# Writing out the loop over four batches on all five engines of a cross-attention and experts kernel

**Profile.** The page is one execution under the profiler, slowest core; times in us unless marked ns, Lnnn a source line. Parts: engine busy times, 40 slices in busy tenths (PEclk is TensorE's granted clock), DMA queues, the critical chain, the costliest instruction groups (busy, mean ns, idle before and its releaser), DMA issues. The chain is left out here.

```text
span 1412.1 us, 18718 instructions
## 1 busy us (share of the span) xinstructions
PE 1378.8 (98%) x6448; PEld 1126.1 (80%) x6448; DVE 943.9 (67%) x1470; ACT 723.4 (51%) x893; POOL 134.9 (10%) x96
## 2 busy tenths in 40 slices
PE   7999999999999999999899999999999999999998
PEld 5889877777996777789777777997777777888887
DVE  6237778765767778467688774777778665665554
ACT  4333565667335665754456667445665752233332
POOL 4130000102100010111001001200010000000000
PEclk9999999999999999999999999999999999999999
DMA  6720001002300000131001002301000235121211
GB/s 218 227 101 20 12 1 34 24 1 79 98 13 1 24 12 23 43 103 32 14 2 34 12 13 79 98 4 54 24 12 23 68 110 167 61 67 45 67 45 60
DMA packets 50096, 74.96 MB, mean 53 GB/s; under 512 B 8240, under 2 KB 30512, under 8 KB 50000
## 3 DMA queue, kind: packets, MB, share of 16 engines
q1 hardware_dynamic: 44112, 51.71, 11.8%
q0 software_dynamic: 5888, 22.03, 4.9%
HBM read 56.75 MB, written 16.84 MB: 52 GB/s over the span
## 5 line engine op out<-in xcount | busy, mean ns | idle before, releaser
L788 DVE TENSOR_TENSOR work<-banks,work 128x1024 fp32r<-128x1024 f32 (+3 forms) x248 | 294.2, 1186 | 158.0 <-ACT banks L722 155.7
L721 ACT ACTIVATE work<-banks 128x1024 fp32r<-128x1024 f32 (+3 forms) x248 | 247.2, 997 | 286.4 <-PE banks L909 278.3
L768 DVE TENSOR_REDUCE a_m_part<-banks 128x1 f32<-128x384 f32 (+1 forms) x640 | 329.7, 539 | 72.3 <-PE banks L883 62.2
L917 PE MATMUL banks<-work,values_hi 128*97 128x512 f32 (+1 forms) x960 | 303.2, 397 | 0.0
L722 ACT ACTIVATE banks<-banks 128x1024 f32<-128x1024 f32 (+3 forms) x248 | 246.0, 992 | 0.0
L883 PE MATMUL banks<-a_kt_hi,a_q_hi 96*128 96x384 f32 (+1 forms) x640 | 203.2, 346 | 3.5 <-DVE a_m_part L768 3.3
L907 PE MATMUL banks<-a_q_hi,a_kt_hi 97*128 97x512 f32 (+1 forms) x480 | 191.6, 399 | 8.2 <-DVE work L788 7.6
L908 PE MATMUL banks<-a_q_lo,a_kt_hi 96*128 96x512 f32 (+1 forms) x480 | 190.9, 398 | 0.0
L909 PE MATMUL banks<-a_q_hi,a_kt_lo 96*128 96x512 f32 (+1 forms) x480 | 189.7, 395 | 0.0
L917 PE MATMUL banks<-work,values_lo 128*97 128x512 f32 (+1 forms) x480 | 189.6, 395 | 0.0
L917 PEld LDWEIGHTS banks<-work,values_hi 128*97 128x97 f32 (+1 forms) x960 | 155.3, 164 | 40.2 <-ACT group_result L731 2.2
(11 more groups left out here) (130 smaller groups left out, 1797.8 us busy)
## 6 DMA issues: line engine op xcount, KB each, us to landing
landing<-context_t POOLq DMA_DIRECT2D x14, 768.0 KB, 7.7
landing<-w_e SPq DMA_DIRECT2D x8, 1024.0 KB, 5.3
queries_t<-queries_leaving SPq DMA_DIRECT2D x24, 256.0 KB, 2.7
queries_landing<-queries_t POOLq DMA_DIRECT2D x16, 384.0 KB, 3.8
sums_spread<-softmax_sums SPq DMA_DIRECT2D x16, 384.0 KB, 3.2
attended_t<-group_result SPq DMA_DIRECT2D x16, 384.0 KB, 3.1
values_lo<-attended_t SPq DMA_DIRECT2D x8, 768.0 KB, 6.1
landing<-wq_t SPq DMA_DIRECT2D x4, 768.0 KB, 6.9
```

The costliest lines, as they stand in the source:

```text
L721: nc.scalar.activation(p_at(0, g)[0:m, cols], s_in[:, cols], ACT.Exp, scale=SCALE)
L768: nc.vector.reduce_max(m_part[:, j, c:c + 1], m_ps[:, n % 2, 0:CHUNKS[c][1]], AX_X).then_inc(mm_reduced, 1)
L788: nc.vector.tensor_tensor(p_at(1, g)[0:m, cols], full[:, cols], p_at(0, g)[0:m, cols], ALU.subtract).then_inc(p_split if whole else p_half ...
L917: last = nc.tensor.matmul(o_ps[0:R, half, :], stationary, moving, start=(t == 0 and n == 0), stop=(t == NTL - 1 and n == 2))
```

**Timings so far.**

- median of 3 runs: 1413.08 us
- the three runs: 1413.08, 1407.13, 1413.32 us
- span of the profiled execution (its own timing is not listed apart): 1412.1 us
- TensorE matmul busy: 1378.8 us (98%)
- VectorE busy: 943.9 us (67%)
- ScalarE busy: 723.4 us (51%)
- GpSimd busy: 134.9 us (10%)
- mean granted TensorE clock: 0.994
- instruction fetches, two queues: 53 packets of 0.87 MB, 43 of 0.35 MB in total

**Computes.**

```
def reference(x, ctx_4096, Wq, Wk, Wv, Wo, W_gate, b_gate, W_e, b_e):
    # cross attention, B, Q, D = 4, 256, 512; H, KV, HD = 16, 4, 96
    latents = layernorm(x)
    hidden = concatenate([ctx_4096, latents], axis=1)          # 1857 rows a batch
    q = (latents @ Wq.T) in 16 heads
    k, v = (hidden @ Wk.T), (hidden @ Wv.T) in 4 groups of heads
    attn = softmax(q @ k.T / sqrt(96))
    x = x + (attn @ v) @ Wo.T
    # experts, E = 8, top 2
    z = layernorm(x)
    top_idx = top_k(z @ W_gate + b_gate, 2)
    y_all = relu(einsum('bsd,edh->bseh', z, W_e) + b_e)
    return x + mean of the two chosen y_all
```

**Patch.** Each engine's `Fori` over the batches becomes a Python `for`, so the program holds three copies of the loop's body, with constants for `b`. What each engine does, and in which order, stays. The loop over the experts isn't touched.

```
@@ gpsimd
             batch(0, None)
-            with pool.Fori(0, B - 1) as b:
+            for b in range(B - 1):
                 batch(b + 1, b)
@@ sync
-            with sp.Fori(0, B - 1) as b:
+            for b in range(B - 1):
                 place_m(b, 0)
                 place_m(b, 1)
@@ scalar
             project(0, None)
-            with act.Fori(0, B - 1) as b:
+            for b in range(B - 1):
                 attend(b)
                 project(b + 1, b)
             attend(B - 1, last=True)
@@ vector
             project(0, None)
-            with dve.Fori(0, B - 1) as b:
+            for b in range(B - 1):
                 attend(b)
                 project(b + 1, b)
             attend(B - 1, last=True)
@@ tensor
             project(0)
-            with pe.Fori(0, B - 1) as b:
+            for b in range(B - 1):
                 attend(b)
                 project(b + 1)
             attend(B - 1)
```

**Effect.** Faster: a run takes 0.58% less time than it did.

The changed kernel takes 1403.95 us (median of 5 runs, 1400.81 to 1405.13) against 1412.31 us for the kernel before (5 runs, 1407.13 to 1413.32). The ratio is 0.9942, 95% interval 0.9924 to 0.9959. The span of the profiled execution falls from 1412.1 to 1401.5 us, by 10.6 us.

The account below looks back on a forecast made before the run. The prediction took TensorE to bound the kernel where the change acts. Removing two branches back (6.29 and 4.30 us, 10.6 us in all) gave 1413.08 - 10.6 = 1402.5 us, range 1398 to 1407.

Parts of the forecast that it names:

- the two backward branches of the batch loop: At the ends of passes in the three-pass batch loop: removing both branches back saves 10.6 us in all.
- ScalarE's idle time without a releaser: Starts of second and third batch: ScalarE sits 4.27 and 3.83 us in "issue" before its second exponential.
- the head of the chain: After each branch back: ScalarE's idle 4.27 and 3.83 us comes first; VectorE's split, then TensorE, wait behind it.
- ready for its second exponential: Starts of second and third batch: ScalarE was taken as ready throughout its 4.27 and 3.83 us idle.
- The sum: Second and third batch starts: 6.29 and 4.30 us over the undisturbed mean of 49.24 us, 10.6 us in all.
- this second loss: Second and third batch starts: TensorE's clock falls to 0.94 and 0.97, its busy time grows by 3.27 and 1.73 us.
- Computed waits and addresses: Steady stretch, third pass against code after the loop: they cost TensorE about 0.06 us, near nothing.
- the strongest way to end slower: Three written-out passes: two 4.3 us stalls each from starved engines, 25.8 us lost, giving 1428 us; slower overall: 0.05.
- the term for the starts of the two batches: Second and third batch starts, 55.53 and 53.54 us, should fall to the last one's level, saving 6.29 and 4.30 us.

**Why the prediction was right, and where its size was off.**

**The cause is ScalarE's branch back.** The forecast said that the cost lay in the two backward branches of the batch loop, and named ScalarE's idle time without a releaser as the head of the chain. That was right: with ScalarE's loop alone written out the kernel took 1403.36 us against 1412.33 us, and with all the others written out and ScalarE's kept it took 1411.10 us. In the profile before, ScalarE stood idle for 4.27 and 3.83 us after its two branches; in the changed kernel it waits 0.84 us there, for TensorE's scores. One reading in the forecast was too strong. It called ScalarE ready for its second exponential through all of that idle time. The scores for it were ready only 2.98 and 2.47 us before it started, so the branch cost ScalarE that much and not the whole. The sum wasn't touched by this, as it was made from the lengths of the two batch starts.

**What it waits for is, by what the runs leave, its own code.** The forecast left this open. With all loops kept and one BRANCH_PREFETCH_HINT at the head of ScalarE's, the kernel took 1403.99 us. The records of the sequencers (ACTq, DVEq, PEldq, POOLq) show the wait in the kernel before. A line gives the engine and operation, the duration in ns, and the start in us; the first record of a pair is the branch back, the second the first instruction behind it. For ScalarE, VectorE and TensorE (the branch alone) at the second batch's start, and for GpSimd at its first branch back:

```profile
L746 ACTq COMPARE_BRANCH  x1: 45/45/45, 420.3 to 420.3; - x1
L746 ACTq FUSED_REGOPS  x1: 50/50/50, 424.8 to 424.8; - x1
...
L867 DVEq COMPARE_BRANCH  x1: 63/63/63, 420.9 to 420.9; - x1
L867 DVEq FUSED_REGOPS  x1: 70/70/70, 424.5 to 424.5; - x1
...
L1011 PEldq COMPARE_BRANCH  x1: 3586/3586/3586, 416.5 to 416.5; - x1
...
L607 POOLq COMPARE_BRANCH  x1: 55/55/55, 592.4 to 592.4; - x1
L607 POOLq FUSED_REGOPS  x1: 59/59/59, 592.6 to 592.6; - x1
```

The branch takes ScalarE 0.045 us, and the next instruction comes 4.5 us later, 4.0 us at the third batch. The instruction behind it is a register operation that waits for no semaphore. At the end of the third pass, where the branch isn't taken, the next record follows after 0.04 us. GpSimd and SyncE, whose passes have about 50 recorded instructions, go on after 0.2 us; the pass of ScalarE has 360, that of VectorE 593 and that of TensorE, on the side of its weight loads, 1519. So here only the engines with long passes wait; that the length decides was not shown, as no run changed it. Three measurements speak for the fetch. With the hint the wait is gone, 0.2 instead of 4.5 us, while the branch and the register operation are still there. Of the five instruction fetches in the 6 us after ScalarE's branch two are gone with it, as many as there are in all when ScalarE's loop alone is kept. And with the 384 KB load of queries beside the branch moved to 16 us after it, the only DMA packets during ScalarE's 2.9 us of standing still were three instruction fetches.

**Why a few microseconds of ScalarE reach the end.** The branch comes where the pipeline is shortest. At the start of a batch's attention TensorE is only a few steps ahead (a step is one tile of keys: scores, exponentials, values), so it runs dry: in the profile before it idled 3.44 and 2.94 us in front of the fourth step's scores. TensorE's timeline of the kernel before has the first of the two:

```profile
428.19 0.80 PE L907 MATMUL banks<-a_q_hi,a_kt_hi 97*128 97x512 f32 x1 [3.44 <-DVE work L788]
428.78 0.63 PE L908 MATMUL banks<-a_q_lo,a_kt_hi 96*128 96x512 f32 x1
```

After that idle time its granted clock is 0.50 from 428.39 to 432.39 us, and 0.67 in the next 4 us; the second matmul above takes 0.63 us, where the 480 of its line have a median of 0.40. The windows view of the kernel before shows it around the second batch's start:

```profile
420.39:424.39 4.00, 4.00 (x18) 3.08 (x18) 0.93 (x2) 0.27 (x1) 0.00 (x0) 1.00 0.38 107
424.39:428.39 4.00, 0.56 (x3) 0.20 (x2) 1.22 (x1) 3.45 (x4) 0.00 (x0) 0.98 0.02 4
428.39:432.39 4.00, 4.00 (x10) 3.11 (x11) 2.34 (x3) 1.26 (x2) 0.00 (x0) 0.50 0.00 0
432.39:436.39 4.00, 4.00 (x14) 3.24 (x13) 2.58 (x4) 1.02 (x2) 0.00 (x0) 0.67 0.00 0
```

The forecast counted this second loss too, and rightly. The second batch's start was 6.34 us longer than 49.19 us, of which 3.27 us was added TensorE busy time (51.61 against 48.34 us): about half of the cost of that branch was slow matmuls after it. At the third batch it was 1.73 of 4.35 us.

**Computed waits and addresses cost nothing.** The forecast put them at 0.06 us in a stretch of 99 us, and that stretch didn't become shorter with constants (99.28 us before, 99.38 us after). With the code written out but the batch number kept in a register, 18688 instructions instead of 16618, the kernel took 1403.91 us, the same as with constants (1403.95 us).

**Written-out code does not starve an engine.** That was the strongest way to end slower, with 1428 us. All four batches start in 49.18 to 49.19 us and the three projection stretches grew by 0.98 us in sum, so here the straight code came in at the pace at which it was used.

**The size: 10.6 us forecast, 8.4 us measured by medians.** The forecast time, 1402.5 us, is 1.4 us below the 1403.95 us measured. The step that was off is the term for the starts of the two batches, 6.29 + 4.30 us, because one profiled execution stood for the median of all. Between the two profiled executions the two starts lost 10.70 us, where 10.6 was forecast. That their spans differ by 10.6 us as well is partly luck: the other stretches changed too, by 1.19 us more in some and 1.09 us less in others, and cancelled. But the profiled one before was slower than its median. An estimate: the profiled execution after took 1403.35 us with a span of 1401.5 us, 1.85 us apart; with the same distance, the profiled one before took 1413.95 us, 1.6 us over its median of 1412.31, while the one after lies 0.6 us under its own. These 2.2 us are the difference between 10.6 and 8.4 us. The forecast time missed by less, 1.4 us, because it started from a median of three runs, 1413.08 us, that was 0.8 us over the later one of five. Single executions of one kernel differ by more than that: with the loop kept on ScalarE alone ten runs spread from 1408.05 to 1415.21 us, with straight code on all engines the five ran from 1400.81 to 1405.13 us.

**What to carry to other kernels.**

Look for idle time without a releaser ("issue") just after each backward branch. Compare each engine's branch record with the one behind it, subtract the wait for input that the engine would have had anyway, compare that pass with the first pass or with a copy outside the loop, and count the slower TensorE clock that follows (here 0.50 for 4 us after 3.44 us of idle time). In this kernel three engines stood still for 3.6 to 4.5 us at a branch back, and only the one whose next instruction was wanted at once, ScalarE, needed its loop written out (1403.36 us) or the hint (1403.99 us). Moving its branch to a place with slack wasn't tried. Here it also paid to keep a 384 KB transfer away from the branch (1407.77 against 1412.24 us), and constants in place of computed waits gave nothing (1403.95 against 1403.91 us).

**What the runs showed that wasn't expected.**

- ScalarE's stall was longer with data moving beside its branch: 4.5 and 4.0 us against 2.9 and 3.0 us. With a 384 KB load moved to 16 us after ScalarE's branch, and every loop kept, the kernel took 1407.77 instead of 1412.24 us: half of the change's gain without writing anything out.
- TensorE and VectorE stand still nearly as long at their branches (3.6 us each at the second batch), and almost none of it shows; no run took the cause of theirs apart. TensorE's sequencer branches at 416.5 us and its branch lasts 3.6 us (0.08 us where it isn't taken), but matmuls issued earlier keep the engine busy until 420.08 us, so its first matmul behind the branch has only 0.23 us of idle time ahead of it. VectorE's sequencer stands still until 424.5 us, when its next input, ScalarE's exponentials, isn't made yet. With only ScalarE's loop written out, the four other loops together cost 0.33 and 0.86 us at the two batch starts.
- One hint instruction on one engine (1403.99 us) equals writing out all five engines' loops (1403.95 us).
